# Weight loads moved to the ScalarE queue, two stores and three table lookups moved in order, in a DLRM tower with compressed interaction

## Chip, cores and metric

One core of one Trainium2 chip. The metric is the device time of one execution in microseconds (us), the median of several runs.

## The reference

For 1024 samples, 39 embedding rows of 16 numbers are looked up. Two interaction layers multiply pairs of fields and mix them with W0 and W1; the sums over the embedding dimension and 16 dense numbers go through a small MLP.

```python
e = jnp.stack([tbl_0[ids[:, 0]], ..., tbl_38[ids[:, 38]]], axis=1)    # (1024, 39, 16)
x = e
outs = []
for W in (W0, W1):                     # (128, 39*39), (128, 128*39)
    inter = (x[:, :, None, :] * e[:, None, :, :]).reshape(B, -1, D)
    x = jnp.einsum('bid,hi->bhd', inter, W)
    outs.append(x.sum(axis=-1))
h = jnp.concatenate(outs + [dense_ctx], axis=1)      # (1024, 272)
h = jnp.maximum(h @ W_top1 + b_top1, 0.0)
h = jnp.maximum(h @ W_top2 + b_top2, 0.0)
y = h @ W_top3
```

## The kernel before

The batch is cut into 32 chunks of 32 samples; four chunks make a tile of 128, for which the second layer and the MLP run. For each chunk GpSimd gathers rows of the tables by indirect DMAs (10 of them, or 6 or 8 in chunks 1 to 16, where rows of the 16 smallest tables come out of one-hot products on TensorE, in "groups" of four tables), into one of eight slots of `emb`. The SyncE queue stores a chunk's gathered rows to a scratch in DRAM and loads them back in the layouts of `items` (the factors of the pairs) and `turn_in`; ScalarE's queue stores the looked-up rows (`store_small`), and the loads of a chunk wait for both. VectorE multiplies pairs, TensorE sums them against W0 in six groups of matmuls and builds `gram`, ScalarE copies out of PSUM. All of SyncE's transfers are issued in program order, so each wait in front of a load also holds the stores behind it; GpSimd's gathers of chunk c wait until chunk c - 8 is stored, since they write the same slot.

Of the kernel before, what the change touches and what calls it, by code (L numbers as in the profile page):

```python
# [13 lines left out]
FIELDS = 39  # L14
# [79 lines left out]
EARLY = CHUNKS  # L94
# [3 lines left out]
LOOKED_UP_AT = ((2, 4), (4,))  # L98
# [7 lines left out]


STORES_AHEAD = range(1, 24)
STORED_AFTER = {1: 2, 2: 2, 3: 2, 4: 3}
LOAD_IDS = {2: 2, 8: 3}  # L110
W1_PIECES = 8
W1_AFTER = {0: range(0, 3), 1: range(3, 4), 2: range(4, 5), 3: range(5, 6), 4: range(6, 8)}
MLP_AFTER = 5
DENSE_ROWS = 32


# [20 lines left out]
def build(nc, ids, ids_small, first_rows, table, small, depth, consts, w0a, w0b, w0_squares, w1, dense, wt1, wtd, wtd_strips, b1, wt2, b2, wt3, out):  # L137
# [4 lines left out]
    with ExitStack() as ctx:  # L142
# [35 lines left out]
        b2_sb = sb("b2_sb", [P, M2])  # L178
# [127 lines left out]
        @block.sync  # L306
        def _(sp):
            def store_part(c, lo, hi, row):
                at, count = row * COLS, (hi - lo) * PACK * COLS
                sp.dma_start(scratch[c, at:at + count].rearrange("(g p d) -> p g d", p=P, d=WIDTH),  # L310
                             emb[:, c % EMB_SLOTS, lo:hi, :]).then_inc(stored[c % 2], 16)

            def store(c):
                if c == 0:
                    sp.wait_ge(first_gathered, 16 * FIRST_PART)
                    store_part(c, 0, FIRST_PART, 0)
                    store_part(c, 1, 1 + AGAIN, AGAIN_AT)
                    sp.wait_ge(*gathers_before[c])
                    store_part(c, FIRST_PART, gathers[c], FIRST_PART * PACK)
                else:  # L320
                    sp.wait_ge(*gathers_before[c])
                    store_part(c, 0, gathers[c], 0)
                    store_part(c, 1, 1 + AGAIN, AGAIN_AT)

            def load(c):
                wait_for_rows(sp, c)
                load_parts(sp, c, FRONT[0:SHARED] if c == 0 else FRONT, front_loaded)

            def load_back(c):
                load_parts(sp, c, BACK[0:1] if c == 0 else BACK, back_loaded)  # L330

            def load_ids(h):
                if h >= 2:
                    sp.wait_ge(hot_done, GROUP * groups_up_to(h - 2))
                at, count = h * EARLY_GROUPS % ID_SLOTS, LOOKED_UP[h] // GROUP
                sp.dma_start(ids_f16[:, at:at + count].rearrange("p g f b -> p (g f b)"),
                             bass.AP(ids_scratch.tensor, (h * SMALL + SMALL - LOOKED_UP[h]) * P,
                                     [[0, P], [1, LOOKED_UP[h] * P]])).then_inc(ids_back[h], 16)

            def load_w1(n):  # L340
                part = slice(n * FIELDS // W1_PIECES, (n + 1) * FIELDS // W1_PIECES)
                sp.dma_start(w1_sb[:, part, :], w1[:, part, :]).then_inc(w1_loaded, 16)

            def load_mlp():
                for dst, src in ((wt1_sb[:], wt1), (wt2_sb[:], wt2), (b2_sb[:], b2), (wt3_sb[:], wt3)):
                    sp.dma_start(dst, src).then_inc(mlp_loaded, 16)

            for dst, src in ((ids_sb[:], ids), (first_sb[:], first_rows)):
                sp.dma_start(dst, src).then_inc(ids_loaded, 16)
            sp.dma_start(consts_sb[:], consts).then_inc(consts_loaded, 16)  # L350
            sp.dma_start(ids_small_sb[:], ids_small).then_inc(ids_small_loaded, 16)
            for n in range(EARLY_GROUPS):
                lo, hi = first_slot[n * GROUP], first_slot[(n + 1) * GROUP]
                sp.dma_start(small_tab[:, lo:hi, :], small[:, lo:hi, :]).then_inc(small_loaded[n], 16)
            for dst, src in ((w0[:], w0a), (w0_other, w0b), (ws[:], w0_squares)):
                sp.dma_start(dst, src).then_inc(w0_loaded, 16)
            for r in range(STRIPS):
                sp.dma_start(dense_sb[r * DENSE_ROWS:r * DENSE_ROWS + WIDTH, :], dense).then_inc(dense_loaded, 16)
            for dst, src in ((wtd_strips_sb[:], wtd_strips), (wtd_sb[:], wtd), (b1_sb[:], b1)):
                sp.dma_start(dst, src).then_inc(dense_loaded, 16)  # L360
            for c in range(ALL):
                if c <= STORES_AHEAD.start or c > STORES_AHEAD.stop:
                    store(c)
                load(c)
                stored_after = STORED_AFTER.get(c, 1) if c in STORES_AHEAD else 0
                if stored_after == 1:
                    store(c + 1)
                load_back(c)
                if stored_after == 2:
                    store(c + 1)  # L370
                load_turned(sp, c)
                if c == 0:
                    sp.wait_ge(ids_stored, 16)
                    load_ids(1)
                if stored_after == 3:
                    store(c + 1)
                if c in LOAD_IDS:
                    load_ids(LOAD_IDS[c])
                for n in W1_AFTER.get(c, ()):
                    load_w1(n)  # L380
                if c == MLP_AFTER:
                    load_mlp()
            sp.wait_ge(score_copied, TILES)
            sp.dma_start(out, y_sb[:]).then_inc(out_stored, 16)
            sp.wait_ge(out_stored, 16)
# [25 lines left out]
        def _(act):  # L411
# [24 lines left out]
            def store_small(h):  # L436
                act.wait_ge(small_ready, groups_up_to(h))
                skipped = SMALL - LOOKED_UP[h]
                at, count = (CIRCLE_AT + CIRCLE - LOOKED_UP[h]) * COLS, LOOKED_UP[h] * COLS
                for x in range(CHUNKS):  # L440
                    c = FIRST_HOT + h * CHUNKS + x
                    act.dma_start(scratch[c, at:at + count].rearrange("(f b d) -> b f d", b=CB, d=WIDTH),
                                  small_emb[x * CB:(x + 1) * CB, h, skipped:SMALL, :]).then_inc(small_stored, 16)

            def copy_x1(c):
                act.wait_ge(x1_done, 2 * (c + 1))
# [68 lines left out]
            share_load()  # L515
            copy_dense(1)
            store_small(0)
            for c in range(ALL):
                k, s = divmod(c, CHUNKS)
                if c in STORED_IN:  # L520
                    store_small(STORED_IN[c])
                if c >= 2 and c != EARLY + 1:
                    for r in range(BANKS):
                        copy_gram(c - 2, r)
                if c in (EARLY, ALL - 1):
                    for r in range(BANKS):
                        copy_gram(c - 1, r)
                if k >= 1 and s == 1:
                    copy_z2(k - 1)
                if k >= 1 and s == 2:  # L530
                    if k == 1:
                        act.wait_ge(mlp_loaded, 64)
                    relu_hid1(k - 1)
                if k >= 1 and s == 3:
                    relu_hid2(k - 1)
                copy_x1(c)
                if k >= 1 and s == 3:
                    copy_score(k - 1)
            for r in range(0, BANKS, 2):
# [149 lines left out]
        def _(pe):  # L689
# [138 lines left out]
            for c in range(ALL):  # L828
                k, s = divmod(c, CHUNKS)
                for g in range(GROUPS):  # L830
                    sum_pairs(c, g)
                    if c == EARLY and g == 3:
                        gram_chunk(c - 1)
                    if g in LOOKED_UP_AT[c == 0][0:len(AMID.get(c, ()))]:
                        small_group(AMID[c][LOOKED_UP_AT[c == 0].index(g)])
                    if k >= 2 and s == 1 and g == 3:
                        second_layer(k - 1)
                    if g == (1 if c + 1 == ALL else GROUPS - 1):
                        sum_squares(c)
                    if g == 1 and c + 1 == ALL:  # L840
                        gram_chunk(c - 1)
                    if k >= 1 and s == 2 and g == 0:
                        if k == 1:
                            pe.wait_ge(mlp_loaded, 64)
                        mlp1(k - 1)
                    if k >= 1 and s == 3 and g == 0:
                        mlp2(k - 1)
                    if k >= 1 and s == 3 and g == 4:
                        mlp3(k - 1)
                if c == EARLY:  # L850
                    pe.wait_ge(w1_loaded, 16 * W1_PIECES)
                    second_layer(0)
                elif 1 <= c < ALL - 1:
                    gram_chunk(c - 1)
# [125 lines left out]
```

## Time and profile before

| | |
|---|---|
| Time, median of 3 runs | 701.07 us (694.04 to 701.65) |
| Profiled execution: its time, its span | 687.0 us, 684.9 us |
| TensorE (PE) busy | 432.2 us, 63% |
| GpSimd (POOL) busy, all but a little of it in the 264 gathers | 258.1 us, 38% |
| VectorE (DVE) busy | 220.2 us, 32% |
| ScalarE (ACT) busy | 90.9 us, 13% |
| Mean DMA traffic | 76 GB/s |

The span is the profiled execution's own length from its first to its last instruction. Busy shares are averages over stages with different limits, so a change in one stage is read from the rows of that stage. "SPq" and "ACTq" are the queues on which SyncE and ScalarE issue transfers; the time beside them is the time to issue, not to move the data. "issue" as what ended a wait means that the profile shows nothing that the engine waited for.

### The profile page before, as it was taken

How to read it: one execution, taken by the hardware profiler on the slowest of the kernel's cores; microseconds unless marked ns; L12 is line 12 of the kernel's file. 1: busy time of each engine (PE TensorE's matmuls, PEld its weight loads, DVE VectorE, ACT ScalarE, POOL GpSimd, SP SyncE). 2: the span in 40 equal slices, each digit the busy share in tenths (PEclk: the TensorE clock that was granted, in tenths of full speed). 3: DMA queues.
4: the chain of work that ended last, by engine and by line, in shares of the span. 5: the costliest groups of instructions: out<-in, count | busy, mean ns of one | idle time of the engine just before them, and what ended most of it. 6: DMA issues, size and time to landing. Idle time of an engine off the chain costs nothing.

```text
span 684.9 us, 10323 instructions
## 1 busy us (share of the span) xinstructions
PE 432.2 (63%) x4272; PEld 395.6 (58%) x4272; DVE 220.2 (32%) x409; ACT 90.9 (13%) x224; POOL 258.1 (38%) x270
## 2 busy tenths in 40 slices
PE   3303217459963930079941117963789999999988
PEld 2100017349952930069940117953688999999988
DVE  6210028146460610056520020423204635456120
ACT  4010010012100210010300000201102203122131
POOL 6777713750375077700077745064550000000000
PEclk9999999559975875579975557985687999999999
DMA  6510006730771273100363322152131554550000
GB/s 162 138 37 7 7 9 158 184 81 11 190 173 41 56 170 83 15 1 1 83 164 73 64 56 50 38 122 59 33 74 41 136 131 106 126 133 13 1 2 0
DMA packets 104077, 51.83 MB, mean 76 GB/s; under 512 B 73696, under 2 KB 86496, under 8 KB 104000
## 3 DMA queue, kind: packets, MB, share of 16 engines
q1 hardware_dynamic: 87772, 48.02, 27.4%
q0 software_dynamic: 8448, 2.18, 3.6%
q10 hardware_dynamic: 7812, 1.00, 0.9%
q8 instruction: 33, 0.54, 0.3%
q14 instruction: 12, 0.10, 0.0%
HBM read 47.20 MB, written 3.95 MB: 75 GB/s over the span
## 4 chain that ended last, share of the span: by engine, by line
PE 50%; another core or an unknown queue 20%; issue 19%; DVE 5%; SPq 3%; DMA 2%; ACT 1%; ACTq 0%; DVEq 0%
PE x_ps L730 26%; PE misc_ps L766 9%; PE gram_ps L751 4%; PE x_ps L738 3%; PE hot_bank L716 2%; DVE hot L612 2%; SPq L286 2%; PE misc_ps L782 2%; DVE pairs L565 2%; PE misc_ps L775 1%; PE misc_ps L774 1%; DMA items<-scratch 1%; SPq L310 1%; DMA scratch<-small_emb 1%
## 5 line engine op out<-in xcount | busy, mean ns | idle before, releaser
L403 POOL DMA_INDIRECT emb<-table_dram,rows_sb x264 | 256.9, 973 | 252.7 <-DMA scratch<-emb 175.4
L730 PE MATMUL x_ps<-w,pairs 127*128 127x128 f32 x1536 | 213.6, 297 | 39.5 <-issue 32.8
L730 PEld LDWEIGHTS x_ps<-w,pairs 127*128 127x128 f32 x1536 | 200.3, 209 | 47.0 <-issue 40.9
L565 DVE TENSOR_TENSOR pairs<-items 127x512 f32<-127x512 f32 x224 | 140.2, 682 | 209.5 <-PE x_ps L738 100.4
L751 PE MATMUL gram_ps<-spread_e,x_sb 32*128 32x80 f32 x1024 | 54.8, 291 | 68.3 <-issue 67.6
L751 PEld LDWEIGHTS gram_ps<-spread_e,x_sb 32*128 32x128 f32 x1024 | 45.8, 199 | 72.9 <-issue 68.5
L766 PE MATMUL misc_ps<-gram,w_sb 128*128 128x128 f32 x624 | 73.5, 278 | 3.9 <-issue 2.8
L716 PE MATMUL hot_bank<-small_parts,hot 125*128 125x48 bf16 x432 | 23.2, 189 | 83.0 <-issue 79.4
L766 PEld LDWEIGHTS misc_ps<-gram,w_sb 128*128 128x128 f32 x624 | 71.9, 195 | 5.0 <-issue 4.8
L716 PEld LDWEIGHTS hot_bank<-small_parts,hot 125*128 125x128 bf16 x432 | 17.1, 100 | 88.8 <-issue 84.9
L449 ACT COPY x_sb<-x_ps 128x512 f32<-128x512 f32 x32 | 18.7, 585 | 301.5 <-PE x_ps L738 195.0
L459 ACT COPY gram<-gram_ps 128x320 f32<-128x320 f32 x126 | 45.8, 454 | 88.6 <-PE misc_ps L775 45.8
L612 DVE TENSOR_TENSOR hot<-ids_f,row_numbers 125x1280 bf16<-125x1280 f16 (+1 forms) x56 | 38.8, 750 | 44.5 <-remote 44.5
L620 DVE TENSOR_REDUCE small_emb<-hot_bank 128x64 f32<-128x192 f32 x12 | 4.2, 346 | 94.4 <-PE hot_bank L716 69.0
L738 PE MATMUL x_ps<-ws,pairs 63*128 63x128 f32 (+1 forms) x256 | 25.0, 305 | 5.9 <-issue 5.9
L738 PEld LDWEIGHTS x_ps<-ws,pairs 63*128 63x128 f32 (+1 forms) x256 | 18.5, 192 | 11.2 <-issue 7.6
L583 DVE TENSOR_TENSOR spread_e<-turned,consts_sb 128x256 f32<-128x256 f32 x64 | 17.8, 320 | 9.8 <-remote 9.7
L696 PE MATMUL gram_ps<-dense_sb,wtd_strips_sb 16*128 16x512 f32 x16 | 10.9, 1069 | 14.2 <-issue 14.2
L716 PE MATMUL misc_ps<-small_parts,hot 125*128 125x48 bf16 x72 | 5.5, 212 | 22.4 <-issue 20.8
L716 PEld LDWEIGHTS misc_ps<-small_parts,hot 125*128 125x128 bf16 x72 | 3.9, 114 | 26.0 <-issue 24.6
L628 DVE TENSOR_TENSOR hid_sum<-misc_ps,dense_part 128x512 f32<-128x512 f32 x7 | 4.8, 691 | 41.7 <-PE misc_ps L775 41.7
L774 PE MATMUL misc_ps<-gram,wt_sb 128*128 128x128 f32 x56 | 13.3, 315 | 4.1 <-issue 4.0
(42 smaller groups left out, 141.1 us busy)
## 6 DMA issues: line engine op xcount, KB each, us to landing
items<-scratch SPq DMA_DIRECT2D x158, 144.0 KB
items<-scratch SPq DMA_DIRECT2D x125, 72.0 KB
emb<-table_dram,rows_sb POOLq DMA_INDIRECT x264
turn_in<-scratch SPq DMA_DIRECT2D x128, 32.0 KB
w_sb<-w_dram SPq DMA_DIRECT2D x7, 320.0 KB
scratch<-emb SPq DMA_DIRECT2D x32, 40.0 KB
scratch<-emb SPq DMA_DIRECT2D x15, 80.0 KB
ids_f<-ids_scratch SPq DMA_DIRECT2D x2, 512.0 KB
```

The source lines that it names most:

```text
L403: pool.indirect_dma_start(out=emb[:, e, g, :], out_offset=None, in_=table, in_offset=bass.IndirectOffsetOnAxis(ap=rows_sb[:, c, g:g + 1], ...
L449: nc.scalar.copy(x1_sb[:, c % 2].rearrange("p (u q) i -> p u (q i)", u=2), x1_ps[:].rearrange("p (u n) -> p u n", u=2)[:, :, 0:2 * H]).the ...
L459: nc.scalar.copy(dst[:, :, r], gram_ps[r][:, 0:gram_cols].rearrange("p (q j b) -> p q j b", j=J, b=SB)).then_inc(done, 1)
L565: last = nc.vector.tensor_tensor(by_block(pairs[0:QUADS, buf, at + x, :]), by_strip(items[0:QUADS, slot, FACTOR[n], :]), by_strip(items[0: ...
L583: last = nc.vector.tensor_tensor(spread_e[:, c % SPREADS, :, lo:hi, :], turned[:, :, at:at + hi - lo, None].to_broadcast([P, BLOCKS, hi - ...
L612: nc.vector.tensor_tensor(hot[0:SP, at % HOTS, 0:depth[f], :], ids_f16[0:SP, id_slot(n), x:x + 1, :].to_broadcast([SP, depth[f], P]), row_ ...
L716: mm = nc.tensor.matmul(hot_ps(n)[:, at:at + PARTS * WIDTH], hot[0:SP, (n * GROUP + x) % HOTS, m, :], small_parts[0:SP, first_slot[f] + m, ...
L730: mm = nc.tensor.matmul(x1_block(q), pairs[0:QUADS, c % 2, 1 + g, q * P:(q + 1) * P], w0[0:QUADS, g, :], start=(g == 0 and q % 2 == 0), st ...
L738: mm = nc.tensor.matmul(x1_block(q), pairs[rows, c % 2, 0, q * P:(q + 1) * P], ws[rows, :], start=False, stop=(c + 1 < ALL), skip_group_ch ...
L751: mm = nc.tensor.matmul(gram_ps[r][:, q * J * SB:(q + 1) * J * SB], x1_sb[rows, c % 2, q, :], spread_e[rows, c % SPREADS, q].rearrange("p ...
L766: mm = nc.tensor.matmul(misc_ps[:, 0:P], w1_sb[:, n, :], gram[:, j, :], start=(n == 0), stop=(n == FIELDS - 1))
L774: nc.tensor.matmul(at, wt1_sb[:, 0, m * P:(m + 1) * P], gram[:, FILL, :], start=True, stop=False)
```

## The change

The eight pieces of W1 and the four MLP weights are issued by ScalarE instead of SyncE. Four pieces of W1 now go out after `store_small(0)`, two after the copy of chunk 0's first-layer result and two after chunk 1's; the MLP weights go out after the copy of chunk 3's, which stands ahead of `store_small(1)` in ScalarE's order. (Before, three pieces went out with chunk 0's loads and the others after those of chunks 1 to 4, the MLP weights after those of chunk 5.) The number in `STORED_AFTER` says where the store of chunk c + 1 stands among the loads of chunk c: 1 between front and back of `items`, 2 behind the back, 3 behind `turn_in`; a chunk not named has 1. So the store of chunk 3 moves ahead of chunk 2's back, that of chunk 5 ahead of chunk 4's `turn_in`, that of chunk 6 behind chunk 5's back. The looked-up groups 5 to 7, in chunks 1 to 3, move on TensorE from behind the third group of pair sums to behind the fifth.

```diff
-STORED_AFTER = {1: 2, 2: 2, 3: 2, 4: 3}
+STORED_AFTER = {1: 2, 3: 2, 4: 2, 5: 2}
 LOAD_IDS = {2: 2, 8: 3}
 W1_PIECES = 8
-W1_AFTER = {0: range(0, 3), 1: range(3, 4), 2: range(4, 5), 3: range(5, 6), 4: range(6, 8)}
-MLP_AFTER = 5
+W1_FIRST = 4
+W1_AFTER = {0: range(4, 6), 1: range(6, 8)}
+MLP_AFTER = 3
...
         @block.sync
...
-            def load_w1(n):
-                part = slice(n * FIELDS // W1_PIECES, (n + 1) * FIELDS // W1_PIECES)
-                sp.dma_start(w1_sb[:, part, :], w1[:, part, :]).then_inc(w1_loaded, 16)
-
-            def load_mlp():
-                for dst, src in ((wt1_sb[:], wt1), (wt2_sb[:], wt2), (b2_sb[:], b2), (wt3_sb[:], wt3)):
-                    sp.dma_start(dst, src).then_inc(mlp_loaded, 16)
...
                 if c in LOAD_IDS:
                     load_ids(LOAD_IDS[c])
-                for n in W1_AFTER.get(c, ()):
-                    load_w1(n)
-                if c == MLP_AFTER:
-                    load_mlp()
...
         @block.scalar
...
+            def load_w1(n):
+                part = slice(n * FIELDS // W1_PIECES, (n + 1) * FIELDS // W1_PIECES)
+                act.dma_start(w1_sb[:, part, :], w1[:, part, :]).then_inc(w1_loaded, 16)
+
+            def load_mlp():
+                for dst, src in ((wt1_sb[:], wt1), (wt2_sb[:], wt2), (b2_sb[:], b2), (wt3_sb[:], wt3)):
+                    act.dma_start(dst, src).then_inc(mlp_loaded, 16)
...
             copy_dense(1)
             store_small(0)
+            for n in range(W1_FIRST):
+                load_w1(n)
             for c in range(ALL):
...
                 copy_x1(c)
+                for n in W1_AFTER.get(c, ()):
+                    load_w1(n)
+                if c == MLP_AFTER:
+                    load_mlp()
...
         @block.tensor
...
-                    if g in LOOKED_UP_AT[c == 0][0:len(AMID.get(c, ()))]:
-                        small_group(AMID[c][LOOKED_UP_AT[c == 0].index(g)])
+                    if g in LOOKED_UP_AT[c <= EARLY][0:len(AMID.get(c, ()))]:
+                        small_group(AMID[c][LOOKED_UP_AT[c <= EARLY].index(g)])
```

## Rows read from the trace of the kernel before

**Rows 1.** Windows: from:to, length, busy us of each engine (instructions), clock, DMA share, GB/s.

```profile
97.00:145.00 48.00, 23.12 (x208) 20.70 (x208) 21.04 (x37) 3.00 (x5) 23.60 (x24) 0.74 0.56 136
145.00:170.00 25.00, 23.41 (x291) 22.30 (x291) 18.38 (x36) 4.69 (x12) 6.30 (x6) 0.81 0.17 37
```

**Rows 2.** Timeline, gathers and a store: start, length, instruction, [idle before, releaser].

```profile
112.07 0.94 POOL L403 DMA_INDIRECT emb<-table_dram,rows_sb  x1 [22.70 <-DMA scratch<-emb]
...
146.34 0.01 SPq L310 DMA_DIRECT2D scratch<-emb  x2
...
147.82 1.01 POOL L403 DMA_INDIRECT emb<-table_dram,rows_sb  x1 [5.12 <-DMA scratch<-emb]
```

**Rows 3.** Timeline, issues of ScalarE's and SyncE's queues around chunk 5's loads.

```profile
168.00 1.93 ACTq L442 DMA_DIRECT2D scratch<-small_emb  x4
...
171.38 2.81 SPq L286 DMA_DIRECT2D items<-scratch  x6
...
179.53 0.90 SPq L346 DMA_DIRECT2D wt_sb<-wt_dram  x2
```

## The prediction

> Where the change acts, from 97 to 205 us, the kernel is bound by gathers and TensorE in turn. While GpSimd ran 24 gathers, TensorE was busy 23.12 of 48 us; in the next 25 us, with 6 gathers, it was busy 23.41 [rows 1]. A long burst of gathers seems to slow TensorE, a short one to cost nothing. Bursts are set by the stores, so the stores' places matter more than the issue times.
>
> Removed from SyncE: three single W1 issues between 97 and 145 us and four MLP issues, at about 0.45 us each (0.90 us for two) [rows 3]: some 1.4 us and 1.8 us. The second gain is taken back: the MLP issues now stand ahead of the second store of looked-up rows, which took 1.93 us from 168.00 and for which chunk 5's loads waited until 171.38 [rows 3]. These start about 1.8 us later, and chunk 6's no earlier than before. W1 used to move in an idle stretch; now 1.3 MB go out about 102 us, beside chunk 1's loads, where 136 GB/s were already moved [rows 1]. At that rate they take some 9 us; I put a third of it, 3 us, on the path.
>
> The store of chunk 5 comes some 4 us earlier than 146.34, so the pause of 5.12 us that parted 24 gathers from the next six [rows 2] shrinks or goes. I put 2 us on this. Moving three lookups behind the fifth group leaves TensorE's work as it is: nothing. Sum: -1.4 + 0 + 3 + 2, about +3.5 us on 701.
>
> The strongest way to a slower end: the pause goes wholly, the six gathers lengthen the slow stretch by their 6 x 1.25 = 7.5 us (0.94 and a gap of 0.3 each), and W1 delays chunk 1 by its full price: about 714 us. The way to a faster one is that the bursts fall apart into shorter pieces: about 688 us.
>
> I forecast 704 us, between 686 and 722; faster by over 1% 0.27, within 1% 0.36, slower by over 1% 0.37.

## The result and the profile after

The kernel became slower.

| | before | after |
|---|---|---|
| Median of ten runs | 694.18 us | 708.81 us |
| Ratio after / before | | 1.0271, 95% interval 1.0217 to 1.0325 |
| Profiled execution's span | 684.9 us | 699.2 us |
| TensorE busy | 432.2 us | 437.9 us |
| GpSimd busy | 258.1 us | 257.9 us |

The first three runs of the kernel before had a median of 701.07 us; over ten it is 694.18 us. The medians take every execution, while the ratios here and below take only those in the faster of two states that executions of one kernel fall into, so that a ratio is not the quotient of the two medians (708.81 over 694.18 is 1.0211). Both engines are busy about as long as before, so the 14.3 us between the profiled spans are for the most part time in which work was not running side by side.

The same two windows as in [rows 1], of the kernel after (from:to, length, busy us of PE, PEld, DVE, ACT, POOL with instructions, granted clock, DMA share, GB/s):

```profile
97.00:145.00 48.00, 25.01 (x228) 22.55 (x228) 21.07 (x37) 3.01 (x5) 23.24 (x24) 0.82 0.65 158
145.00:170.00 25.00, 13.56 (x155) 13.05 (x155) 12.06 (x24) 4.00 (x10) 6.48 (x7) 0.66 0.12 30
```

The first window is no worse. In the second TensorE ran 13.56 us of 25 instead of 23.41, beside about as many gathers (7 instead of 6). The timeline of the kernel after shows why the second is different; the rows answer to [rows 2] (gathers and the store of chunk 5) and [rows 3] (ScalarE's and SyncE's issues).

```profile
114.76 1.08 POOL L392 DMA_INDIRECT emb<-table_dram,rows_sb  x1 [25.36 <-DMA scratch<-emb]
...
191.76 0.95 POOL L392 DMA_INDIRECT emb<-table_dram,rows_sb  x1 [38.45 <-DMA scratch<-emb]
...
139.58 1.43 SPq L311 DMA_DIRECT2D scratch<-emb  x2
...
175.78 0.83 ACTq L440 DMA_DIRECT2D wt_sb<-wt_dram  x2
...
177.92 2.17 ACTq L431 DMA_DIRECT2D scratch<-small_emb  x4
...
182.60 5.08 SPq L287 DMA_DIRECT2D items<-scratch  x10
```

The two gather rows are the only ones between 112 and 192 us whose idle time is longer than the usual 0.3 us. So the 24 gathers of chunks 10 to 12 and the six of chunk 13 now run as one burst of 30, from 114.76 to 153.3 us; before, the store of chunk 5 went out at 146.34, and 5.12 us without gathers parted them [rows 2]. Now it goes out at 139.58, before the 24 are done.

What such a burst does to TensorE is seen in its own timeline at the end of the burst, first before and then after.

```profile
142.87 0.37 PE L730 MATMUL x_ps<-w,pairs 127*128 127x128 f32 x1 [2.42 <-issue]
144.97 0.37 PE L738 MATMUL x_ps<-ws,pairs 64*128 64x128 f32 x1 [1.73 <-issue]
146.38 1.23 PE L738 MATMUL x_ps<-ws,pairs 64*128 64x128 f32 x7 [1.04 <-issue]
147.53 2.01 PE L751 MATMUL gram_ps<-spread_e,x_sb 32*128 32x80 f32 x32
149.47 5.31 PE L730 MATMUL x_ps<-w,pairs 127*128 127x128 f32 x24
```

```profile
145.97 0.29 PE L754 MATMUL gram_ps<-spread_e,x_sb 32*128 32x80 f32 x1 [2.51 <-issue]
148.76 0.29 PE L754 MATMUL gram_ps<-spread_e,x_sb 32*128 32x80 f32 x1 [2.51 <-issue]
151.56 0.29 PE L754 MATMUL gram_ps<-spread_e,x_sb 32*128 32x80 f32 x1 [2.51 <-issue]
...
156.47 0.29 PE L754 MATMUL gram_ps<-spread_e,x_sb 32*128 32x80 f32 x1 [2.51 <-issue]
157.88 1.19 PE L754 MATMUL gram_ps<-spread_e,x_sb 32*128 32x80 f32 x15 [1.11 <-issue]
```

Late in a burst TensorE starts one matmul in about 2.8 us, waiting for nothing that the profile shows ("issue"); a few us after the last gather it runs on at its pace. Before, the last gather of the burst ended at 142.7 and TensorE ran again from 146.38; after, at 153.3 and from 157.88. Other engines lag too: VectorE's sum of looked-up rows began at 152.28 in the kernel after, 30 us after the matmuls that it needed. So did ScalarE's copy of chunk 1's sums, for which TensorE's work on chunk 2 waits. In the kernel after it waits only for these sums; here are the last of their matmuls, and the copy:

```profile
128.28 0.59 PE L741 MATMUL x_ps<-ws,pairs 63*128 63x128 f32 x2 [1.08 <-issue]
...
158.05 0.59 ACT L446 COPY x_sb<-x_ps 128x512 f32<-128x512 f32 x1 [45.57 <-remote]
```

The copy came 29 us after the last matmul of the sums ended by the profile, and 4.7 us after the last gather. So it is not the slow start of matmuls alone that held chunk 1 up. The ends of matmuls are modelled in a profile; whether these two ended late, or the news of their end came late, is not shown.

### The profile page after: what moved, and what is told of

It is laid out like the page before. It is cut to its first block, busy times and chain, and to the rows that moved or that the text cites. A ratio compares the mean times of both kernels' runs of the same rounds, so it can differ in the third digit from the quotient of the medians.

```text
span 699.2 us, 10323 instructions
## 1 busy us (share of the span) xinstructions
PE 437.9 (63%) x4272; PEld 399.6 (57%) x4272; DVE 220.2 (31%) x409; ACT 90.7 (13%) x224; POOL 257.9 (37%) x270
## 4 chain that ended last, share of the span: by engine, by line
PE 55%; issue 25%; another core or an unknown queue 14%; ACT 2%; DMA 2%; DVE 1%; ACTq 1%; SPq 1%; DVEq 0%
PE x_ps L733 28%; PE misc_ps L769 10%; PE gram_ps L754 7%; PE x_ps L741 4%; PE hot_bank L719 2%; PE misc_ps L785 2%; PE misc_ps L777 1%; PE misc_ps L778 1%; DMA items<-scratch 1%; DVE pairs L568 1%; ACT small_parts L418 1%; ACT dense_part L404 1%; SPq L287 1%; ACTq L431 0%
## 5 line engine op out<-in xcount | busy, mean ns | idle before, releaser
L733 PE MATMUL x_ps<-w,pairs 127*128 127x128 f32 x1536 | 220.9, 298 | 99.5 <-issue 93.0
L733 PEld LDWEIGHTS x_ps<-w,pairs 127*128 127x128 f32 x1536 | 203.7, 210 | 109.7 <-issue 104.7
L719 PE MATMUL hot_bank<-small_parts,hot 125*128 125x48 bf16 x432 | 21.5, 189 | 54.9 <-issue 48.4
L741 PE MATMUL x_ps<-ws,pairs 64*128 64x128 f32 (+1 forms) x256 | 28.1, 310 | 7.9 <-issue 7.9
L741 PEld LDWEIGHTS x_ps<-ws,pairs 63*128 63x128 f32 (+1 forms) x256 | 20.2, 196 | 14.5 <-issue 10.9
L404 ACT ACTIVATE dense_part<-gram_ps,b_sb 128x512 f32<-128x512 f32 x8 | 5.2, 687 | 80.4 <-remote 80.4
L461 ACT COPY z_sb<-misc_ps 128x128 f32<-128x128 f32 x8 | 2.1, 266 | 102.7 <-PE misc_ps L769 82.0
```

The lines of the kernel that those rows point to most:

```text
L719: mm = nc.tensor.matmul(hot_ps(n)[:, at:at + PARTS * WIDTH], hot[0:SP, (n * GROUP + x) % HOTS, m, :], small_parts[0:SP, first_slot[f] + m, ...
L733: mm = nc.tensor.matmul(x1_block(q), pairs[0:QUADS, c % 2, 1 + g, q * P:(q + 1) * P], w0[0:QUADS, g, :], start=(g == 0 and q % 2 == 0), st ...
L741: mm = nc.tensor.matmul(x1_block(q), pairs[rows, c % 2, 0, q * P:(q + 1) * P], ws[rows, :], start=False, stop=(c + 1 < ALL), skip_group_ch ...
```

## Experiments

Theory A is that the lost pauses in the gathers are the cause, B that it is the weights on ScalarE's queue, C the later lookups. Times are medians of four to thirteen executions, where nothing else is said; the ratio is to the kernel before, run on the same chip in the same series.

**Only the stores' new places.**

```diff
-STORED_AFTER = {1: 2, 2: 2, 3: 2, 4: 3}
+STORED_AFTER = {1: 2, 3: 2, 4: 2, 5: 2}
```

> The kernel before with only the new places of the stores. Theory A (two short pauses in the gathers, of 5.1 us before chunk 13 and 2.8 us before chunk 15, let TensorE run at its pace; the change closes them, and 12 gathers then fall into stretches in which TensorE hardly issues): the store of chunk 5 goes out at about 142 us instead of 146, both pauses shrink to 1 us or less, and the time rises by 8 to 15 us over the kernel before. Rival B (the weights on ScalarE's queue collide with chunk 1's loads and hold up the second store of looked-up rows): no change within 3 us of the kernel before. Rival C (the later lookups): the same as B here.

Measured: 703.99 us, ratio 1.0241 (1.0157 to 1.0325), 16 us over the kernel before at 688.02 us. The pause before chunk 13 is gone (30 gathers from 114.94 us on), while a pause of 2.06 us before chunk 15 remains. (In its profiled execution chunk 1's loads already began 2.7 us later than before, at 106.06 against 103.40 us, ahead of anything that this edit moves.) This part of the change alone costs nearly what the whole change does, and B and C are not needed for that.

**Only the weights on ScalarE's queue.** The kernel before with `load_w1` and `load_mlp` moved as in the change, and `STORED_AFTER` and `LOOKED_UP_AT` as they were.

> The kernel before with only the W1 and MLP weights moved to ScalarE's queue. Theory A: the pause before chunk 13 stays, the one before chunk 15 shrinks since the MLP issues no longer stand between the stores of chunks 6 and 7; with 2 to 3 us for the later start of the gathers the time rises by 2 to 9 us over the kernel before. Rival B: all of the 14 us, so 12 to 16 us over the kernel before. Rival C: nothing.

Measured: 702.47 us, ratio 1.0216 (1.0123 to 1.0308), 14 us over the kernel before. In size this is what B expected, and more than A did. The trace shows how it comes about:

```profile
118.03 0.94 POOL L392 DMA_INDIRECT emb<-table_dram,rows_sb  x1 [28.71 <-DMA scratch<-emb]
151.48 0.94 POOL L392 DMA_INDIRECT emb<-table_dram,rows_sb  x1 [2.93 <-DMA scratch<-emb]
...
109.09 0.97 SPq L311 DMA_DIRECT2D scratch<-emb  x2
...
160.84 0.58 ACT L446 COPY x_sb<-x_ps 128x512 f32<-128x512 f32 x1 [49.04 <-remote]
```

The store of chunk 2 was issued at 109.09 us and let the gathers go on only at 118.03, 8.9 us later; before, issue at 107.79 to restart at 112.07 was 4.3 us. Six W1 pieces travel beside it. The burst therefore ends 5.9 us later, the store of chunk 5 is issued 2.2 us behind its end (150.75 after 148.55) instead of 3.6 us, and the pause shrinks from 5.12 to 2.93 us. TensorE was not back at its pace when the gathers went on; it was from 160.73 us. Chunk 1's sums are copied at 160.84 us instead of 147.64: 5.96 us of these 13.2 go with the later burst, and the other 7.2 us are about what six more gathers take. The MLP weights were issued only behind that point. So B's collision happens, and by this trace a little over half of what it costs up to here comes by way of A's pause, though A had expected the pause to stay; no run parts the two.

**Only the later lookups.**

```diff
-                    if g in LOOKED_UP_AT[c == 0][0:len(AMID.get(c, ()))]:
-                        small_group(AMID[c][LOOKED_UP_AT[c == 0].index(g)])
+                    if g in LOOKED_UP_AT[c <= EARLY][0:len(AMID.get(c, ()))]:
+                        small_group(AMID[c][LOOKED_UP_AT[c <= EARLY].index(g)])
```

> The kernel before with only the lookups of chunks 1 to 3 behind the fifth group. Theory A and rival B: within 3 us of the kernel before. Rival C (the sum of the looked-up rows comes later and holds VectorE's products for the next chunk): 8 us or more over the kernel before.

Measured: 692.57 us, ratio 1.0082 (1.0001 to 1.0164), with a pause of 6.77 us before chunk 13. The 4.6 us lie between the two expectations, and the interval reaches from nothing to 1.6%, so a cost of some us is neither shown nor ruled out. What C needs is not in the trace: chunk 1's sums were copied at 148.55 us, 0.9 us later than before.

**The whole change, with gathers held back twice.**

```diff
+PAUSES = {13: 1, 15: 5}
...
                     pool.wait_ge(*stored_before[c - EMB_SLOTS])
+                if c in PAUSES:
+                    pool.wait_ge(x1_done, 2 * (PAUSES[c] + 1))
```

> The kernel after, where GpSimd also waits for the end of chunk 1's first-layer sums before it gathers chunk 13, and for the end of chunk 5's before it gathers chunk 15; nothing else is changed, so this only holds gathers back. Theory A: TensorE recovers in both pauses and the time falls by 8 to 15 us against the kernel after, to within 1% of the kernel before. Rivals B and C: the gathers start later and nothing comes back, so the time stays that of the kernel after or rises by up to 10 us.

Measured: 693.84 us, ratio 1.0103 (1.0031 to 1.0175), where the change without these waits had 1.0271. An added wait makes the kernel faster. Its gathers of chunk 13 started late by the wait, and TensorE recovered in it:

```profile
150.53 1.44 POOL L395 DMA_INDIRECT emb<-table_dram,rows_sb  x1 [3.90 <-remote]
...
149.61 1.20 PE L757 MATMUL gram_ps<-spread_e,x_sb 32*128 32x80 f32 x14 [1.80 <-issue]
150.74 6.86 PE L736 MATMUL x_ps<-w,pairs 127*128 127x128 f32 x40
```

TensorE ran its 40 matmuls of pair sums in 6.86 us although gathers were going again. At that time the kernel after was still starting one matmul in 2.8 us.

**The whole change, with the first of the two pauses only.** `PAUSES = {13: 1}`.

> The kernel after, where GpSimd waits for the end of chunk 1's first-layer sums before it gathers chunk 13; the second pause is not made. Theory A: six of the twelve gathers are put back beside a TensorE that runs, worth 6 x 1.25 = 7.5 us, so 6 to 9 us below the kernel after, and chunk 1's sums are copied near 150 us instead of 158. Rivals B and C (the weights on ScalarE's queue, the later lookups): the time of the kernel after or above it.

Measured: 699.00 us beside 695.52 us, ratio 1.0043 (0.9973 to 1.0113); chunk 1's sums were copied at 150.22 us.

```profile
150.96 1.44 POOL L395 DMA_INDIRECT emb<-table_dram,rows_sb  x1 [3.68 <-remote]
...
150.22 0.59 ACT L449 COPY x_sb<-x_ps 128x512 f32<-128x512 f32 x1 [37.76 <-remote]
```

The first pause gives back nearly everything, some 16 us (2.3%) by the two ratios, where A had expected 6 to 9. Chunk 1's copy is 7.8 us earlier than in the kernel after; where the rest comes from is not shown, as the profiled execution was itself one of the longest of its run (705.54 us). That the second pause adds anything is not to be seen, since the two intervals overlap. This half of theory A falls: only the pause before chunk 13 is shown to matter.

**The whole change, with most later gathers left out.**

```diff
+        kept = {c: range(gathers[c]) if c < 17 else range(6, 10) if c < 25 else range(9, 10) for c in range(ALL)}
-        counted = {c: gathers[c] - (FIRST_PART if c == 0 else 0) for c in range(ALL)}
+        counted = {c: len(kept[c]) - (FIRST_PART if c == 0 else 0) for c in range(ALL)}
...
-                for g in range(gathers[c]):
+                for g in kept[c]:
```

> The kernel after, where chunks 17 to 24 gather only 4 of their 10 column groups and chunks 25 to 31 only 1; 111 of the 264 gathers are left out, those samples are computed from rows that lie in the slot from earlier chunks, and all stores, loads and matmuls remain. Theory A in its general form (while gathers run on without a pause TensorE hardly issues, so most gathers add their 1.25 us to the end): 111 x 1.25 = 139 us less, 560 to 610 us, and no long stretch of slow TensorE behind 300 us. Rival D (TensorE is slowed by the traffic of stores and loads, or by its own clock, and gathers only happen at the same time): within 20 us of the kernel after.

Measured, in a single execution: 530.93 us, 178 us below the kernel after: more than A's 139 us and below its range, and far from D's 20 us. That is 1.60 us for each of the 111 gathers left out, above their own cadence of 1.25 us; the remaining short groups, parted by pauses, cost little. A window from 300 us to the end, of this kernel and then of the kernel after:

```profile
300.00:529.00 229.00, 224.74 (x2484) 217.28 (x2482) 100.33 (x196) 52.31 (x139) 20.32 (x19) 1.00 0.42 104
```

```profile
300.00:699.00 399.00, 302.28 (x3012) 285.82 (x3012) 129.00 (x249) 60.49 (x160) 102.33 (x107) 0.83 0.28 65
```

With 19 gathers in the window TensorE is busy 98% of it at the full clock, while the queues move 104 GB/s; with 107 gathers it is busy 76% at 65 GB/s. The traffic of stores and loads does not slow it. Nor had it been waiting for gathered rows: in this window 92.3 of the 96.2 us that the kernel after lists as TensorE's waits are "issue", while the kernel with few gathers lists none of these. A part of the 1.60 us may be the granted clock, 1.00 against 0.83; the run does not part the two.

## Why the forecast had the right direction and too small a size

The main cause of the slower time: a long run of gathers nearly stops TensorE and holds back the engines that wait for its results, and the change closed the pause of 5.12 us that parted the 24 gathers of chunks 10 to 12 from the six of chunk 13. With GpSimd made to wait for the end of chunk 1's sums before it gathers chunk 13, and nothing else undone, the changed kernel went from a ratio of 1.0271 (1.0217 to 1.0325) against the kernel before to 1.0043 (0.9973 to 1.0113). The forecast saw that a long burst slows TensorE; the step that failed is the price of the lost pause, put at 2 us where the traces show some 7.5 us, six gathers of 1.25 us. That slower was forecast says less than it seems: its chance was 0.37, against 0.36 for within 1%.

How the runs line up at this place:

| kernel | gathers start, us | pause before chunk 13, us | chunk 1's sums copied, us | ratio |
|---|---|---|---|---|
| before | 112.07 | 5.12 | 147.64 | 1 |
| lookups alone | 113.52 | 6.77 | 148.55 | 1.0082 |
| whole change, two pauses added | 114.93 | 3.90 | 149.79 | 1.0103 |
| whole change, this pause added | 115.52 | 3.68 | 150.22 | 1.0043 |
| whole change | 114.76 | none | 158.05 | 1.0271 |
| stores alone | 114.94 | none | 158.38 | 1.0241 |
| weights alone | 118.03 | 2.93 | 160.84 | 1.0216 |

The kernels that keep a pause until TensorE has recovered have chunk 1's sums copied by about 150 us, the others at 158 or later. In the two kernels with added waits the pause lasts, by its making, until chunk 1's sums are done. In six of the seven the copy comes 2.9 to 5.1 us after the last gather ahead of the pause, or of the burst where there is none (before, 142.70 us; whole change, 153.31 us); with the weights alone it comes 2.2 us after the six gathers behind the pause (158.66 us). By these traces the copy goes with the end of the gathers rather than with the last matmul of the sums, which in the whole change ended, by the profile, 29 us ahead of it.

Point by point:

- *The store of chunk 5 goes out earlier and the pause shrinks or goes: put at 2 us.* The mechanism was right; the size was the step that failed. The pause went wholly. Chunk 1's sums came 10.4 us later (158.05 against 147.64): 2.7 us because the gathers started later (114.76 against 112.07), and 7.5 us, 6 x 1.25, because six more gathers fell into the slow stretch. The forecast had this price, 7.5 us, in its slower case and gave the likeliest case a quarter of it, though its own reckoning, a store some 4 us earlier, left only 1.1 us of a pause of 5.12 us; the store came 6.8 us earlier (139.58 against 146.34). (The terms of that slower case, 7.5 and 9 us less the 1.4 us gained, come to 716 us on 701 and not to the 714 that it gave.) With only the stores moved the kernel took 703.99 us beside 688.02 us.

- *1.3 MB of W1 beside chunk 1's loads: put at 3 us on the path.* 2.7 us of this is in the trace of the whole change, but on another path than was thought. Chunk 1's sums on TensorE began less than 1 us later (113.40 us against 112.45). What came late was the store of chunk 2: issued at 107.87 us, it let the gathers go on 6.9 us later, where it had been 4.3 us. The five kernels with the weights on ScalarE's queue all show it, with 6.4 to 8.9 us, while the three without have 4.3 to 4.9 us. Two more pieces than the forecast reckoned went out at 111.90 us, and only three of the eight had moved in an idle stretch before. The kernel before and then after, from 97 to 112 us:

```profile
97.00:112.00 15.00, 10.74 (x119) 10.30 (x119) 11.96 (x21) 2.70 (x5) 0.00 (x0) 1.00 0.38 90
```

```profile
97.00:112.00 15.00, 11.01 (x120) 10.58 (x119) 9.65 (x17) 2.53 (x5) 0.00 (x0) 1.00 0.64 164
```

  The DMA engines' share rose from 0.38 to 0.64. With the weights alone moved the store took 8.9 us to let the gathers go on, and the pause shrank to 2.93 us, too short; the kernel took 702.47 us beside 688.02 us. The Trainium skill says, in "DMA: Bandwidth & Descriptors", section "Issuing engines are not separate DMA queues", that transfers started by ScalarE, SyncE or GpSimd run on the same 16 DMA engines and interleave. By that rule a second queue takes nothing out of the way of the first, and the trace agrees with its 6.9 us against 4.3.

- *SyncE is rid of its weight issues, 1.4 us gained; the MLP issues cost back what they gave, 0.* The gain was not seen: the store of chunk 5 stood 36.6 us behind the first of chunk 1's loads with only the stores moved (142.63 after 106.06) and 36.4 us in the whole change (139.58 after 103.22), so taking the weight issues off SyncE brought it forward by 0.2 us. And the MLP issues did more than cancel. Chunk 5's loads started 6.8 us after chunk 3's copy (182.60 after 175.78), where it was 3.4 us (171.38 after 168.00): the four issues and a small gap take 2.1 us ahead of the store of looked-up rows, and the rest passes between that store's issue and the loads that wait for it, with 1 MB of weights in flight.

- *The later lookups: nothing.* Alone they gave 692.57 us beside 688.02 us, a ratio of 1.0082 (1.0001 to 1.0164). Nothing and some us are both within this; in the kernel with the pause put back they are still moved, and its ratio of 1.0043 (0.9973 to 1.0113) leaves them at most some 1%.

- *The sum of +3.5 us on 701.* It came to 14.6 us (708.81 against 694.18). The forecast of 704 us lies nearer to 708.81 than its sum deserves, because it was set on a median of three runs that was 7 us above the median of ten.

The parts do not add up: 2.4% for the stores alone and 2.2% for the weights alone, but 2.7% for all, since by the traces each of the two spoils the same pause. That the slowing comes with the gathers themselves was shown in a kernel with 111 later gathers left out: 530.93 us in one execution, 178 us less. It is not the amount of data moved either; in this window of the whole change hardly anything but gathers moved data (320 of 480 packets, the others four loads of SyncE):

```profile
142.00:158.00 16.00, 2.13 (x12) 2.09 (x11) 5.17 (x10) 0.00 (x0) 8.57 (x10) 0.50 0.08 9
```

The DMA engines were 8% busy at 9 GB/s, and up to 157.88 us TensorE started seven matmuls, with "issue" in front of each; the other five counted are the first of those with which it runs on. No packet of the instruction queues moved in these 16 us, so loading of code does not explain it either. The granted clock of 0.50 (the 1.2 GHz level) goes with an engine that hardly worked before; a matmul of 0.29 us with 2.51 us of waiting before it is not explained by a clock. The Trainium skill says, in "SBUF — State Buffer", section "SBUF: two separate sides", that a DMA and a compute engine cannot slow each other at SBUF, where their ports are separate. The trace agrees as far as it goes: over the whole kernel the mean of a pair-sum matmul, whose end is modelled, stayed at 297 and 298 ns, and the time between matmuls grew.

What stays open: by which way the gathers hold up TensorE's issue, and whether the engines that wait for it are late by the same way; that the added pause before chunk 15 does anything (the ratios 1.0103 and 1.0043 have overlapping intervals); and how what is left beside the first pause, some tenths of a per cent to 1%, divides between the MLP weights, W1 and the lookups.

## What to carry to other kernels

When two activities hinder each other, a place where one of them stands idle may be what lets the other run, so ask of every idle stretch that a change fills who was using it. When loads move to another queue, see whether their bytes now travel beside a short transfer that others wait for; here it brought the first queue's store 0.2 us forward and made that of chunk 2 release the gathers 6.9 us after its issue instead of 4.3. Where two parts of a change can each destroy the same thing, measure each part alone: here 2.4% and 2.2% alone made 2.7% together.

## What the hardware showed that was not expected

Gathers and TensorE got on for a while and then no longer. In the first few us of a burst TensorE ran nearly at its pace, late in it it started one matmul in 2.8 us, and it recovered 3.7 us after the last gather in the kernel before (142.7 to 146.38) and 4.6 us after it in the kernel after (153.3 to 157.88). A pause of 2.93 us behind a run of 24 gathers was not enough. Fifteen gathers in short groups, with pauses of 2.71 us and more between them, left TensorE busy 46 of 50 us (the kernel with few later gathers, 250 to 300 us):

```profile
250.00:300.00 50.00, 46.08 (x588) 44.09 (x585) 29.09 (x55) 8.42 (x22) 13.39 (x15) 0.97 0.41 98
```

Other engines were held up at the same time. ScalarE and VectorE took up TensorE's results some 30 us after their last matmul in the kernel after, and with the pause added GpSimd's own wait for chunk 1's sums ended at 150.96 us, 3.7 us after the last gather, though the last matmul of these sums had ended at 126.4 us by the profile. SyncE's issues grew longer: in the kernel after, four of them took 1.72 us early in the burst (at 120.11 us) and 3.52 us later in it (at 141.70 us).

```profile
120.11 1.72 SPq L302 DMA_DIRECT2D turn_in<-scratch  x4
...
141.70 3.52 SPq L302 DMA_DIRECT2D turn_in<-scratch  x4
```
